# Products of zeros on TensorE ahead of the sums of three attention loops and the ranks of a sort

**Trace summary.** The page is one execution under the profiler, slowest core; times in us unless marked ns, Lnnn a source line. Parts: engine busy times, 40 slices in busy tenths (PEclk is TensorE's granted clock), DMA queues, the critical chain, the costliest instruction groups (busy, mean ns, idle before and its releaser), DMA issues. The chain is left out here.

```text
span 5589.3 us, 80742 instructions
## 1 busy us (share of the span) xinstructions
PE 3853.0 (69%) x20241; PEld 2380.6 (43%) x20242; DVE 3508.0 (63%) x6686; ACT 1409.2 (25%) x3151; POOL 1397.7 (25%) x1357
## 2 busy tenths in 40 slices
PE   2678588877685666658566653885999667774476
PEld 1344343333333655423355542452444345453465
DVE  8987876665434777663477766762101446667798
ACT  2530000111021333211133321330100145553355
POOL 0420000000003777200277730000000077772000
PEclk7975599998896677679778766997999856666677
DMA  0000400112142666303366640984575155553441
GB/s 4 0 0 28 169 12 35 67 73 91 46 189 85 183 182 183 73 8 150 102 181 183 183 95 19 307 264 165 198 288 213 49 170 160 160 160 73 137 121 50
DMA packets 339209, 678.54 MB, mean 121 GB/s; under 512 B 49533, under 2 KB 239998, under 8 KB 316542
## 3 DMA queue, kind: packets, MB, share of 16 engines
q1 hardware_dynamic: 279165, 512.31, 27.0%
q0 software_dynamic: 59904, 164.51, 11.0%
HBM read 509.90 MB, written 166.75 MB: 121 GB/s over the span
## 5 line engine op out<-in xcount | busy, mean ns | idle before, releaser
L1037 POOL DMA_INDIRECT g_e_got<-relation_table,g_e_idx x832 | 808.9, 972 | 1807.4 <-ACT g_e_idx L957 1586.3
L1037 POOL DMA_INDIRECT ga_e_got<-gat_table,ga_e_idx x416 | 468.9, 1127 | 1319.3 <-ACT ga_e_idx L957 1193.2
L1633 PE MATMUL psum<-adj_hot_s,adj_hot_d 128*128 128x512 f16 (+1 forms) x2912 | 625.7, 379 | 136.7 <-issue 85.3
L1137 PE MATMUL psum<-g_e_wtd,g_e_hot 128*128 128x136 f32 x1664 | 519.3, 414 | 96.8 <-DVE g_e_wtd L1295 92.4
L1633 PEld LDWEIGHTS psum<-adj_hot_s,adj_hot_d 128*128 128x128 f16 x2912 | 278.4, 103 | 484.6 <-issue 162.3
L1137 PE MATMUL psum<-ga_e_wtd,ga_e_hot 128*128 128x260 f32 x832 | 392.7, 602 | 114.9 <-DVE ga_e_wtd L1295 114.5
L1616 DVE TENSOR_SCALAR adj_hot_s<-adj_wide,adj_node 128x3200 f16<-128x3200 f16 x416 | 435.5, 1047 | 0.0
L1089 PE MATMUL psum<-g_q,g_e_hot_q 128*128 x2496 | 371.3, 271 | 85.8 <-issue 44.0
L1137 PEld LDWEIGHTS psum<-g_e_wtd,g_e_hot 128*128 128x128 f32 x1664 | 353.4, 266 | 123.9 <-DVE g_acc L1308 64.7
L1887 PE MATMUL psum<-ggn_adj_buf,ggn_M 128*128 128x512 f32 (+1 forms) x1050 | 403.7, 547 | 2.5 <-PEq L653 2.5
L1089 PEld LDWEIGHTS psum<-g_q,g_e_hot_q 128*128 128x128 bf16 x2496 | 277.4, 122 | 138.4 <-issue 90.2
(11 more groups left out here) (480 smaller groups left out, 7164.6 us busy)
## 6 DMA issues: line engine op xcount, KB each, us to landing
ggn_adj_buf<-adjacency_t SPq DMA_DIRECT2D x75, 1600.0 KB, 7.6
relation_table<-g_tab_out SPq DMA_DIRECT2D x50, 1024.0 KB, 3.9
adjacency<-adj_cum SPq DMA_DIRECT2D x25, 1600.0 KB, 5.2
gd_ring<-adjacency_t SPq DMA_DIRECT2D x125, 320.0 KB, 3.0
g_e_hot_q<-by_dst_gather SPq DMA_DIRECT2D x208, 128.0 KB, 3.8
g_e_hot<-by_dst_scatter SPq DMA_DIRECT2D x52, 512.0 KB, 4.2
g_e_hot_p<-by_dst_gather SPq DMA_DIRECT2D x208, 128.0 KB, 2.2
nb_cum<-adjacency SPq DMA_DIRECT2D x25, 1024.0 KB, 12.7
```

The lines of the kernel that those rows point to most:

```text
L1037: pool.indirect_dma_start(got[:, q, u, :], None, table[:, :], bass.IndirectOffsetOnAxis(ap=idx[:, q, u:u + 1], axis=0)).then_inc(s_got[q], 16)
L1137: pe.matmul(k.psum[:, SUM_BANK + u, 0:FW], hot[:, b, q * GRP + u, :], wtd[:, q, u, :], start=True, stop=True).then_inc(s_sum[u], 1)
L1633: last = pe.matmul(k.psum[:, b, 0:n], hot_d[:, q, :], hot_s[:, q, at:at + n], start=False, stop=False, skip_group_check=True)
```

**Timings so far.**

| what | value |
|---|---|
| median of 3 runs | 5584.41 us (5583.7 to 5589.46) |
| profiled execution's own time, and its span | 5591.19 us, 5589.3 us |
| mean granted TensorE clock | 0.786 |
| busy shares: TensorE, weight loads, VectorE, ScalarE, GpSimd | 69%, 43%, 63%, 25%, 25% |
| 700 to 800 us: TensorE busy of 100 us, clock | 86.56 us, 0.96 |
| 1600 to 1700 us (before an attention loop): the same | 90.30 us, 0.95 |
| 1800 to 1900 us (first `g` loop): the same, GpSimd gathers | 69.22 us, 0.65, 78 |
| 4950 to 5050 us (`ga` loop): the same, GpSimd gathers | 74.53 us, 0.67, 70 |
| sums of `g` on TensorE (line 1137) | 1664, 414 ns each |
| sums of `ga` on TensorE (line 1137) | 832, 602 ns each |

**Reference program.**

```python
# the first network, twice (8 heads of 16 features)
a = (kw * q_i).sum(-1) * pri[:, etype].T / SQRT_D     # one score per edge and head
amax = jax.ops.segment_max(a, dst, num_segments=n)
ex = jnp.exp(a - amax[dst])
den = jax.ops.segment_sum(ex, dst, num_segments=n)
alpha = ex / (den[dst] + 1e-16)
agg = jax.ops.segment_sum(alpha[..., None] * m, dst, num_segments=n)
...
# the last network, first layer (4 heads of 64 features)
e = jax.nn.leaky_relu(s_src[src] + s_dst[dst], NEG_SLOPE)
m = jax.ops.segment_max(e, dst, num_segments=n_nodes)
w = jnp.exp(e - m[dst])
denom = jax.ops.segment_sum(w, dst, num_segments=n_nodes)
out = jax.ops.segment_sum(alpha[:, :, None] * h[src], dst, num_segments=n_nodes)
```

**Patch.** Before the eight ranking products of a position, TensorE multiplies zero weights with 416 columns four times and writes the result into columns 8 to 423 of the rank's bank, which nothing reads. Before each sum of an attention loop it multiplies zeros with `IDLE` columns twice, 376 in `g` and 252 in `ga`, into the columns of the sum's bank behind the sum. Both stand after the waits that guard the bank. `zeros16` and `iota16` are constants that exist already.

```diff
--- before.py
+++ after.py
@@ -496,6 +496,8 @@
                 def rank(i, h):
                     pe.wait_ge(s_less[h], i + 2)
                     pe.wait_ge(s_hot[h], i + 1)
+                    for _ in range(4):
+                        pe.matmul(k.psum[:, 4 + h, G:G + T], k.zeros16[:, :], k.iota16[:, :], start=True, stop=True)
                     for u in range(G):
                         last = pe.matmul(k.psum[:, 4 + h, u:u + 1], less[:, h, u, :], k.ones16[:, 0:1],
                                          start=True, stop=True)
@@ -846,6 +848,7 @@
     W2 = 2 * heads
     MV = W2 + 1
     lanes = TG * heads
+    IDLE = min(s.T, 512 - FW)
     Q_BANK, MAX_BANK, TOP_BANK, SUM_BANK = 0, 2, 3, 4
     assert TG * MV <= 512 and P + lanes <= 512 and FW <= 512
 
@@ -1134,6 +1137,9 @@
                             pe.wait_ge(s_wtd[q], r + 3)
                             pe.wait_ge(s_wide, r + 2)
                         pe.wait_ge(s_acc[u], r * RND + (q + 1))
+                        for _ in range(2):
+                            pe.matmul(k.psum[:, SUM_BANK + u, FW:FW + IDLE], k.zeros16[:, :], k.iota16[:, 0:IDLE],
+                                      start=True, stop=True)
                         pe.matmul(k.psum[:, SUM_BANK + u, 0:FW], hot[:, b, q * GRP + u, :], wtd[:, q, u, :],
                                   start=True, stop=True).then_inc(s_sum[u], 1)
```

**After the run.** The edit cost 1.1% of the run time.

The kernel became slower: 5649.9 us as a median of 4 runs (5640.48 to 5658.51) beside 5586.93 us, a ratio of 1.0108 with a 95% interval of 1.0084 to 1.0131. The profiled execution took 5647.7 us and its span is 5645.8 us, 56.5 us longer than before, at a mean granted TensorE clock of 0.834 instead of 0.786. The clock went up and the time went up too.

What follows compares the result with a forecast made beforehand. The prediction took TensorE's products to bound the sort and GpSimd's gathers the attention loops; 5584 - 30 (sort) - 5 (loops) = 5549 us, range 5525 to 5592.

Steps and rivals of the forecast that it cites:

- 30 us less: Sort: 41 us at most over 52 positions, about 30 us left after slow starts and longer hand-overs.
- I expect the busier engine to be granted the full clock: Sort: with the zeros, TensorE's clock would rise from 0.50, the 1.2 GHz level, to the full clock.
- two other stretches: Stretches at 700 and 1600 us, TensorE 87% and 90% busy, clock near 0.95, taken as grounds for the sort.
- the old work: Sort: TensorE's work without the zeros, about 3 us a position, would fall to about 1.6 us at full clock.
- VectorE did not become the bound: Sort: VectorE, no longer waiting on TensorE, was to set the pace at 2.35 us a position.
- The prediction's way to slower: Clock does not rise: 208 loop positions lose 0.7 us each, the sort 1 us a position; about 5780 us; slower 0.15.
- VectorE's 2.35: Sort: VectorE's time in us a position without its waits, (6.28 - 1.59) / 2.
- 1.1 us a position: Sort: cost of four 416-column zero products, 0.26 us each from line 340; about 0.7 us at full clock.
- the prediction had 5 us: Three attention loops, held by GpSimd's gathers: a faster TensorE returns at most some 15 us, taken as 5.

**Why the prediction was wrong.**

The main cause of the slowdown is the sort, from which the prediction expected 30 us less and which took 41.3 us more. Four products of zeros went ahead of each rank on an engine that had almost no idle time and ran at 1.2 GHz, and it stayed at 1.2 GHz. With the zeros in the sort alone the kernel took 5647.33 us beside 5594.57 us, and the sort's compares spanned 198.9 us instead of 157.7; with the zeros in the loops alone it took 5591.53 us. Another 10.3 us lie in the adjacency stage, which follows the sort and has no new instruction, and for which the prediction had no term; together that is 51.6 of the 56.5 us by which the profiled execution became longer.

- **The step that failed: "I expect the busier engine to be granted the full clock".** It was drawn from two other stretches, where TensorE was 87% and 90% busy at a clock near 0.95. In the sort the engine came to be busy for 140.00 of 140 us, and the granted clock stayed 0.50. All that was to follow fell with it: the old work did not halve, and VectorE did not become the bound. The prediction's way to slower, a clock that does not rise, came true in the sort (it put the loss there at 1 us a position; 0.81 us was measured) and not in the loops, where the clock did rise.
- **The sign was there in the trace before the change.** The prediction read TensorE's share in the sort from a window that ran on behind it, 111.02 of 140 us, and so 79%. Windows that end with the sort, of the kernel before, give this, with a window of the bucketing just ahead of it:

```profile
200.00:280.00 80.00, 54.06 (x277) 24.17 (x274) 80.00 (x174) 43.84 (x138) 39.77 (x35) 1.00 0.00 0
...
362.00:420.00 58.00, 55.63 (x489) 32.86 (x489) 44.31 (x38) 3.30 (x18) 0.00 (x0) 0.50 0.00 0
420.00:480.00 60.00, 57.04 (x494) 33.84 (x492) 45.02 (x39) 3.48 (x19) 0.00 (x0) 0.50 0.00 0
```

  The sort was 96% and 95% busy at 0.50, the bucketing 68% busy at 1.00. Busy time did not tell the clock in this kernel, and there was hardly any idle time left for the zeros to fill. The Trainium skill's page "TensorE: Matmul & The Clock Gate", section "What's actually happening", says that the gate's monitor sets the clock "based on how busy the PE has been recently". If the busy time of a profile were what that sentence means, the saturated sort would have run at 2.4 GHz; the trace shows 0.50 from 362 to 480 us before the change and from 420 to 560 us after it, and the measurement decides.
- **What held the clock down instead.** The sort broadcasts its keys with products of 512 columns over a single row. With these taken over 64 rows (the same columns and the same spacing of the products, the added weights zero) and the zeros kept, the granted clock rose to 1.00 and the compares spanned 142.9 us instead of 199.0. Over 128 rows they spanned 136.4 us, 21 us less than before the change where the prediction had 30, and the kernel took 5583.31 us beside 5594.57. At the full clock a position took 2.67 us, where the prediction had counted on VectorE's 2.35. With ones for weights in place of zeros the clock stayed at 0.50 (5641.93 us), so it was not the zero weights. Without the zeros the broadcast over 128 rows gave 0.59 to 0.66 and 144.9 us, so the full clock came with the rows and the zeros together.
- **The price of the zeros.** The prediction put them at 1.1 us a position, or 0.7 us at the full clock. They took 1.39 us at 1.2 GHz and 0.70 us at 2.4 GHz; the row behind the 1.1 us, 24 products in 6.33 us, lies in a stretch with a granted clock of 0.71, and so between the two levels. Of the 1.39 us, 0.81 us came through, as (199.0 - 157.7) / 51 between compares; the rest took the place of idle time and of a slow stretch: the eight products that move the slots had spread over 1.08 us in every second position, although their one-hots were ready, and take 0.35 us after. (The trace has a register instruction ahead of nearly each of them; that these made the spread is likely and not shown.)
- **The loops came out nearly as forecast.** The clock rose there, from 0.80 to 0.93 in a stretch of the second `g` loop, the zeros fitted in, and no gain can be seen (the prediction had 5 us, less than these runs tell apart), since GpSimd's gathers set the pace: 0.95 us and 0.30 us of issue each, before and after. With the zeros in the loops alone the ratio was 0.9993 (0.9983 to 1.0002).
- **What stays open.** The adjacency stage, whose instructions did not change, became longer wherever the sort had the added products, and only there, in one trace of each of the eight kernels. It took 755.5 to 755.7 us in the kernel before, with the loops' zeros alone, and with the broadcast over 128 rows without zeros. It took 766.0 us after the change, 765.0 us with the sort's zeros alone, 761.0 us with ones in the sort, and with the zeros and the broadcast over 64 or 128 rows 763.5 and 767.8 us, where the sort is shorter than before. So it follows the added products and not the length of the sort or its clock. TensorE's idle time there that is put down to nothing the profile shows ("issue") is 85.3 us in the three traces without these products and 95.8 to 97.2 us in the five with them. Why it grows, no run shows.

**What to carry to other kernels.**

Before an engine is given idle work to raise its clock, read its busy share and its granted clock in a window that holds the stage and nothing else: a stage that is 95% busy at half clock has little room for the work, and here that was the sign that more busy time would not raise the clock. Look for how the stage's products differ from those of the fast stages; here some were products over one row, and to widen them cost no column. (Widened, and with the zeros, they moved the clock from 0.50 to 1.00. But the gain of a stage is not yet the gain of the kernel: 21 us in the sort were 11 us at the end, and without any zeros the wider broadcast alone gave 13 us in the sort and, beside 5590.75 us, a kernel of 5586.18 us. Whether the zeros pay for themselves even at the full clock these runs do not tell: the intervals, 0.9969 to 0.9989 with them and 0.9978 to 0.9998 without, overlap.) A higher clock is worth time only where TensorE sets the pace; in the gather-bound loops it was worth nothing.

**What the runs showed of the hardware that was not expected.**

- TensorE was busy without a gap for 140 us and had the 1.2 GHz level all the while. With the 512-column broadcasts over 64 rows instead of one, and the zeros as before, it came to have the 2.4 GHz level, 1.00 from 420 to 480 us, at the same spacing of products.
- The weights of the added products, all zero or all one, made no difference to the clock in the sort: 0.50 both times.
- Behind a product over one row or over 64 the next weight load of 128 rows stood in the open: at 1.2 GHz a broadcast product and the four behind it took 1.07 us with one row, 1.08 us with 64 and 0.85 us with 128.
